# Second attention in 32-bit floats without low halves, and the loads on two DMA queues, in an audio tower on eight cores

**Profiler page.** The page is one execution under the profiler, slowest core; times in us unless marked ns, Lnnn a source line. Parts: engine busy times, 40 slices in busy tenths (PEclk is TensorE's granted clock), DMA queues, the critical chain, the costliest instruction groups (busy, mean ns, idle before and its releaser), DMA issues.

```text
span 106.4 us, 4090 instructions; the slowest of 8 cores (103.6 to 106.4 us)
## 1 busy us (share of the span) xinstructions
PE 94.1 (88%) x1727; PEld 84.3 (79%) x1727; DVE 71.3 (67%) x201; ACT 46.3 (44%) x121; POOL 27.6 (26%) x82
## 2 busy tenths in 40 slices
PE   3965979589999999999999999999969889599990
PEld 3954967389999999999888778898858679499880
DVE  4920005950379974674776999999898599588981
ACT  4000002500479234543457735777395258357430
POOL 6999305000020345000153490060101001001300
PEclk9999999967999999999999999999999999957999
DMA  0899999998993000000000000000000001000104
GB/s 1 247 221 256 268 209 215 231 217 334 223 217 101 6 0 3 0 0 0 0 6 9 0 6 0 6 0 6 6 0 6 6 0 46 0 6 6 37 25 120
DMA packets 3019, 8.09 MB, mean 76 GB/s; under 512 B 346, under 2 KB 1217, under 8 KB 2873
## 3 DMA queue, kind: packets, MB, share of 16 engines
q1 hardware_dynamic: 3001, 7.83, 29.0%
HBM read 7.27 MB, written 0.57 MB: 74 GB/s over the span
## 4 chain that ended last, share of the span: by engine, by line
PE 68%; DMA 14%; DVE 7%; SPq 5%; issue 4%
PE ps L1220 17%; DMA raw<-x 14%; PE ps L1190 11%; PE ps L1445 5%; PE ps L1430 5%; PE ps L1397 4%; PE ps L1356 4%; PE ps L1366 4%; PE ps L1418 3%; PE ps L1244 2%; SPq L406 2%; PE ps L1306 2%; PE ps L1402 2%; PE ps L1307 2%; PE ps L1246 1%
## 5 line engine op out<-in xcount | busy, mean ns | idle before, releaser
L1220 PE MATMUL ps<-w_raw,raw 120*128 120x192 f32 (+3 forms) x144 | 27.5, 344 | 3.3 <-DMA raw<-x 3.3
L1220 PEld LDWEIGHTS ps<-w_raw,raw 120*128 120x128 f32 (+3 forms) x144 | 24.7, 196 | 4.5 <-issue 2.4
L552 POOL TENSOR_TENSOR o<-pvs,rc 110x192 f32<-110x192 f32 x6 | 3.0, 513 | 24.9 <-DVE rc L1025 24.9
L595 ACT ACTIVATE h<-ps 128x192 f32<-128x192 f32 (+1 forms) x6 | 1.9, 324 | 15.8 <-DVE st L887 15.8
L887 DVE BATCH_NORM_STATS2 st<-ps 128x6 f32<-128x192 f32 (+1 forms) x6 | 2.2, 363 | 9.7 <-PE ps L1220 9.7
L595 ACT ACTIVATE v<-ps 46x384 f16<-46x384 f32 (+2 forms) x14 | 5.9, 418 | 3.0 <-PE ps L1402 2.8
L532 POOL TENSOR_TENSOR ve<-mv,eps 128x1 f32<-128x1 f32 (+1 forms) x12 | 2.4, 196 | 18.5 <-DVE mv L889 18.5
L1356 PE MATMUL ps<-x2T,w_qk 128*64 128x92 f16 x240 | 6.5, 204 | 0.5 <-issue 0.5
L534 POOL TENSOR_TENSOR rs<-ve,minus_half 128x1 f32<-128x1 f32 (+1 forms) x12 | 6.6, 551 | 0.9
L595 ACT ACTIVATE p2T<-ps 128x552 f16<-128x552 f32 x8 | 4.9, 630 | 4.4 <-PE ps L1445 3.0
L1397 PE MATMUL ps<-w_v,x2T 128*46 128x96 f16 x160 | 5.8, 207 | 1.0 <-issue 1.0
(11 more groups left out here) (151 smaller groups left out, 225.2 us busy)
## 6 DMA issues: line engine op xcount, KB each, us to landing
raw<-x SPq DMA_DIRECT2D x3, 720.0 KB, 18.0
raw<-x SPq DMA_DIRECT2D x6, 240.0 KB, 7.7
late<-late_in SPq DMA_DIRECT2D x1, 1293.0 KB, 21.5
w_raw<-w_tok_in SPq DMA_DIRECT2D x3, 360.0 KB, 7.2
raw<-x SPq DMA_DIRECT2D x1, 540.0 KB, 25.0
out<-h2b SPq DMA_DIRECT2D x5, 96.0 KB, 1.7
wqk<-wqk_in SPq DMA_DIRECT2D x1, 384.0 KB, 12.0
wv<-wv_in SPq DMA_DIRECT2D x1, 192.0 KB, 12.4
```

The costliest lines, as they stand in the source:

```text
L595: return nc.scalar.activation(out_, in_, ACT.Copy, scale=scale)
L1220: last = mm(bank("tok", t)[0:n, 0:D], raw[rows, x_chunk(t, j)], w_raw[rows, j, :], start=j == 0, stop=j == KC - 1)
```

**Starting point.**

- time, median of 3 executions: 109.04 us (108.48 the fastest)
- the profiled execution's own time: 108.2 us
- span of the profiled core (slowest of 8): 106.4 us
- TensorE matmuls busy: 94.1 us, 88%
- VectorE busy: 71.3 us, 67%
- ScalarE busy: 46.3 us, 44%
- GpSimd busy: 27.6 us, 26%
- loads from HBM: 7.27 MB in all

**Reference program.**

```python
h = tok(x)                                    # einsum('bnf,ef->bne', patches, W) + b, patches (128, 46, 1440)
h = h + attn(layernorm(h))                    # softmax(causal(q @ k.T)) @ v, no scale, width 192
h = h + ffn(layernorm(h))

def ffn(x):                                   # 12 heads of 16, 8 experts of rank 16, top 2
    qkv = x @ W_qkv.T + b_qkv
    probs = softmax(x @ W_gate.T + b_gate)
    dispatch = keep_top_2(probs)
    qkv += sum_n dispatch[n] * (x @ A[n].T) @ B_lora[n].T * 2.0
    q, k, v = split_heads(qkv)
    out = softmax(q @ k.T * 16 ** -0.5) @ v   # no mask: the change acts here
    return out @ W_proj.T + b_proj
```

**Patch.** In the second attention Q, K, the values and the transposed exponentials stay in f32. `ql`, `kl`, `cvl` and `p2l` go; the three f16 products become one f32 product, so a pair of clips has 12 f32 matmuls in `s_` (32 rows, 92 columns) and 12 in `pv` (128 rows, 34 columns) where it had 36 f16 ones each. ScalarE's copies stay, into f32. The loads are dealt out to SyncE's and ScalarE's queues. The order of work of all engines and RING, the order of the PSUM banks, are new.

```diff
-        qs = sb("qs", [P, NUNIT, 2, HT], F16)
-        ks = sb("ks", [P, NUNIT, 2, 2, HT], F16)
-        v2_room = sb("v2", [P, CLIPS * 2 * HEADS * (HD + 1)], F16)
-        v2 = v2_room[:].rearrange("p (a o c j e) -> p a o c j e", a=2, o=2, c=CLIPS, j=PAIRS_OF_HEADS)
+        qs = sb("qs", [P, NUNIT, HT])
+        ks = sb("ks", [P, NUNIT, 2, HT])
+        v2_room = sb("v2", [P, CLIPS * HEADS * (HD + 1)])
+        v2 = v2_room[:].rearrange("p (o c j e) -> p o c j e", o=2, c=CLIPS, j=PAIRS_OF_HEADS)
 
         mx = sb("mx", [P, NPAIR, HEADS])
         df = sb("df", [P, 2, HEADS, NT])
         p2 = sb("p2", [P, 2, HEADS, SLOT])
-        p2T = sb("p2T", [P, 2, 2, PAIRS_OF_HEADS, P], F16)
...
+        def load_w(eng, q):
+            eng.dma_start(w_raw[0:KR, KP * q:KP * (q + 1), :], w_tok_in[:, KP * q:KP * (q + 1), :]).then_inc(s_w[q], 16)
+
+        def load_xp(eng, t, q):
+            if q == 0:
+                eng.wait_ge(s_onerow, 1)
+            eng.dma_start(raw[0:KR, x_part(t, q)], x[:, x_part(t, q)]).then_inc(s_xp[PARTS * t + q], 16)
+
+        def load_bt(eng):
+            eng.dma_start(w_raw[KR:KR + 1, 0, :], b_tok_in).then_inc(s_bt, 16)
...
-            load_bt()
-            load_w(0)
-            load_xp(0, 0)
-            load_xp(1, 0)
-            load_w(1)
-            load_xp(0, 1)
-            load_xp(1, 1)
-            load_w(2)
-            load_xp(0, 2)
-            load_xp(1, 2)
-            load_wqk()
-            load_wv()
-            load_bq()
-            load_x(2)
-            load_x(3)
-            load_late()
-            load_x(4)
-            load_x(5)
+            load_bt(sp)
+            load_w(sp, 0)
+            load_w(sp, 1)
+            load_xp(sp, 1, 1)
+            load_xp(sp, 0, 2)
+            load_wqk(sp)
+            load_x(sp, 3)
+            load_x(sp, 4)
+            load_x(sp, 5)
             store(0)
...
-            def qh(u):
+            def qc(u):
                 act.wait_ge(p_q, u + 1)
-                copy(qs[:, u, 0, :], bank("q", u)[:, 0:HT]).then_inc(s_qh, 1)
-
-            def kh(u):
+                copy(qs[:, u, :], bank("q", u)[:, 0:HT]).then_inc(s_q, 1)
+
+            def kc(u):
                 act.wait_ge(p_k, u + 1)
                 if u == 0:
                     act.wait_ge(s_kmask, 1)
                 for odd in range(2):
-                    nc.scalar.activation(ks[:, u, 0, odd, :], bank("k", u)[:, 0:HT], ACT.Identity, scale=k_mask[:, odd:odd + 1]).then_inc(s_kh, 1)
-
-            def cvh(u):
+                    nc.scalar.activation(ks[:, u, odd, :], bank("k", u)[:, 0:HT], ACT.Identity, scale=k_mask[:, odd:odd + 1]).then_inc(s_k, 1)
+
+            def cvc(u):
                 act.wait_ge(p_cv, u + 1)
                 if u == 0:
                     act.wait_ge(s_v2z, 1)
                 for odd in range(2):
-                    copy(v2_place(u, odd, 0), v2_bank(u, odd), VS / WS).then_inc(s_cvh, 1)
+                    copy(v2_place(u, odd), v2_bank(u, odd), VS / WS).then_inc(s_v2, 1)
 
             def ex2(p):
                 act.wait_ge(s_df, p + 1)
...
-            def p2h(p):
+            def p2c(p):
                 act.wait_ge(p_p, p + 1)
                 if p == 0:
                     act.wait_ge(s_p2z, 2)
                 if p > 1:
                     act.wait_ge(p_pv, p - 1)
-                copy(p2T_used(p, 0), ps_p_used(p)).then_inc(s_p2h, 1)
+                copy(p2T_used(p), ps_p_used(p)).then_inc(s_p2T, 1)
...
+            load_xp(act, 0, 0)
+            load_xp(act, 1, 0)
+            load_xp(act, 0, 1)
+            load_w(act, 2)
+            load_xp(act, 1, 2)
+            load_wv(act)
+            load_bq(act)
+            load_x(act, 2)
+            load_late(act)
...
-            def ql(u):
-                dve.wait_ge(s_qh, u + 1)
-                nc.vector.tensor_tensor(qs[:, u, 1, :], bank("q", u)[:, 0:HT], qs[:, u, 0, :], ALU.subtract).then_inc(s_ql, 1)
-
-            def kl(u):
-                dve.wait_ge(s_kh, 2 * u + 2)
-                for odd in range(2):
-                    low(ks[:, u, 1, odd, :], bank("k", u)[:, 0:HT], ks[:, u, 0, odd, :], k_mask[:, odd:odd + 1], s_kl)
-
-            def cvl(u):
-                dve.wait_ge(s_cvh, 2 * u + 2)
-                for odd in range(2):
-                    low(v2_place(u, odd, 1), v2_bank(u, odd), v2_place(u, odd, 0), VS / WS, s_cvl)
-
             def mx2(p):
...
-            def p2l(p):
-                dve.wait_ge(s_p2h, p + 1)
-                nc.vector.tensor_tensor(p2T_used(p, 1), ps_p_used(p), p2T_used(p, 0), ALU.subtract).then_inc(s_p2l, 1)
...
             def s_(p):
 
                 u, half = p // 2, p % 2
-                pe.wait_ge(s_ql, u + 1)
-                pe.wait_ge(s_kl, 2 * u + 2)
+                pe.wait_ge(s_q, u + 1)
+                pe.wait_ge(s_k, 2 * u + 2)
                 bank_free(pe, "s", p)
                 for c in range(CHUNKS):
-                    for n, (q_part, k_part) in enumerate(SPLIT):
-                        for b, wide in enumerate((SLOT, NT)):
-                            for g in range(2):
-                                rows = slice(SLOT * half + 2 * HD * g, SLOT * half + 2 * HD * (g + 1))
-                                t0 = PT * c + NT * b
-                                last = mm(two_banks("s", p)[SLOT * b:SLOT * b + wide, g, PT * c:PT * (c + 1)],
-                                          qs[rows, u, q_part, t0:t0 + wide], ks[rows, u, k_part, :, t0:t0 + NT], start=n == 0, stop=n == 2)
+                    for b, wide in enumerate((SLOT, NT)):
+                        for g in range(2):
+                            rows = slice(SLOT * half + 2 * HD * g, SLOT * half + 2 * HD * (g + 1))
+                            t0 = PT * c + NT * b
+                            last = mm(two_banks("s", p)[SLOT * b:SLOT * b + wide, g, PT * c:PT * (c + 1)],
+                                      qs[rows, u, t0:t0 + wide], ks[rows, u, :, t0:t0 + NT], start=True, stop=True)
                 last.then_inc(p_s, 1)
...
-                pe.wait_ge(s_cvl, 2 * (p // 2) + 2)
-                pe.wait_ge(s_p2l, p + 1)
+                pe.wait_ge(s_v2, 2 * (p // 2) + 2)
+                pe.wait_ge(s_p2T, p + 1)
                 bank_free(pe, "pv", p)
                 for j in range(PAIRS_OF_HEADS):
-                    for n, (p_part, v_part) in enumerate(SPLIT):
-                        for b, wide in enumerate((SLOT, NT)):
-                            last = mm(pv_heads(p)[SLOT * b:SLOT * b + wide, 2 * j:2 * j + 2, :], p2T[:, p % 2, p_part, j, SLOT * b:SLOT * b + wide],
-                                      v2[:, v_part, :, 2 * p + b, j, :], start=n == 0, stop=n == 2)
+                    for b, wide in enumerate((SLOT, NT)):
+                        last = mm(pv_heads(p)[SLOT * b:SLOT * b + wide, 2 * j:2 * j + 2, :], p2T[:, p % 2, j, SLOT * b:SLOT * b + wide],
+                                  v2[:, :, 2 * p + b, j, :], start=True, stop=True)
...
@@ -1475,117 +1432,117 @@
             tok(2, 0)
             tok(2, 1)
             g_(0)
-            v_(0)
-            v_(1)
+            tok(3, 0)
             tok(2, 2)
             sc(0)
             sc(1)
-            tok(3, 0)
+            v_(0)
+            pt(0)
+            tok(3, 1)
             xt(2)
-            pt(0)
             pt(1)
-            tok(3, 1)
-            av(0)
-            v_(2)
-            g_(1)
-            av(1)
             tok(3, 2)
             tok(4, 0)
+            g_(1)
             tok(4, 1)
+            xt(3)
+            sc(2)
             tok(4, 2)
+            pt(2)
+            v_(1)
+            av(0)
+            tok(5, 0)
+            av(1)
+            xt(4)
+            tok(5, 1)
+            v_(2)
+            g_(2)
+            av(2)
+            v_(3)
+            v_(4)
             yt(0)
-            sc(2)
             yt(1)
-            xt(3)
-            tok(5, 0)
...
```

More of the change, by code:

```diff
@@ L192, in audio_tower @@
         p2 = sb("p2", [P, 2, HEADS, SLOT])
-        p2T = sb("p2T", [P, 2, 2, PAIRS_OF_HEADS, P], F16)
+        p2T = sb("p2T", [P, 2, PAIRS_OF_HEADS, P])
         rc = sb("rc", [P, NPAIR, HEADS])
@@ L281, in audio_tower @@
         p_q = sem("q_done")
-        s_qh = sem("q_high")
-        s_ql = sem("q_low")
+        s_q = sem("q_copied")
         p_k = sem("k_done")
-        s_kh = sem("k_high")
-        s_kl = sem("k_low")
+        s_k = sem("k_copied")
         p_cv = sem("v2_done")
-        s_cvh = sem("v2_high")
-        s_cvl = sem("v2_low")
+        s_v2 = sem("v2_copied")
         s_h2b = sem("h2b_ready")
@@ L296, in audio_tower @@
         p_p = sem("p2_transposed")
-        s_p2h = sem("p2T_high")
-        s_p2l = sem("p2T_low")
+        s_p2T = sem("p2T_copied")
         p_pv = sem("attn2_done")
@@ L314, in audio_tower @@
                  "yt": (s_x2l, lambda n: n + 1), "ga": (s_ad, lambda n: TILES_BY[n]), "at": (s_adl, lambda n: n + 1),
```

(397 more changed lines are left out.)

**Estimate beforehand.** TensorE was taken to bound the kernel from 21.6 to about 102 us. The sum was 109.0 - 3 - 0.7 + 2.5 + 1 - 1 = 107.8 us, range 104.0 to 111.5.

**Outcome.** Run time went up by 4.2%.

| | before | after |
|---|---|---|
| median of all executions beside each other | 109.87 us | 115.61 us |
| executions that the ratio rests on | 108.48, 109.04 us | 113.2, 113.47 us |
| ratio after to before | | 1.042 (95% interval 1.030 to 1.055) |
| TensorE records, span of core 2 | 1727, 104.6 us | 1535, 111.4 us |
| VectorE busy, core 2 | 71.2 us | 56.4 us |

The change made the kernel 4.2% slower.

The account below looks back on a forecast made before the run.

Parts of the forecast that it names:

- with equal shares: Start, two load queues: third tile of x lands after 4.4 MB instead of 3.8, up to 2.9 us later; 1 us taken.
- the DMA as a whole: Loads: DMA was already over 90% busy, so two queues would barely move the end.
- the price of the f32 products: TensorE, second attention: pair's scores 0.47 us against 0.49, values' loads 1.1 against 0.68; up to 3.4 us more, 2.5 taken.
- what the f32 attention gives back: Low halves off VectorE: about 3 us from TensorE's gaps, plus 0.7 us from one low half in the tail's chain.
- VectorE's relief: Some 15 us of low halves leave VectorE, mostly beside TensorE's path; savings of 3 and 0.7 us counted.
- a wait of 1.29 us: TensorE's gap ahead of a pair's scores, counted among the gaps that taking low halves off VectorE can give back.
- the new orders: Order of work before 60 us: should fill gaps, 1 us less.
- the strongest way to a loss: Small f32 products not side by side or loads double, third tile 2.9 us late: about 111.5 us; slower by over 2%: 0.21.

**Why the prediction was wrong.**

I forecast 107.8 us, a gain of 1%, and the kernel became 4.2% slower, 113.2 and 113.47 us against 108.48 and 109.04, outside my range.

**The main cause: the loads on two queues bring the third tile of x seven us later.** TensorE could start on it at 28.6 us instead of 21.6. Undoing only the loads brought the changed kernel from 113.3 to 105.7 us, and the third tile's products started at 20.4 to 22.4 us instead of 28.1 to 29.5; putting only the loads into the kernel before raised it from 107.9 to 117.4 us. The rest of the change is a gain of 2.2 us (107.9 to 105.7), which the loads turn into a loss of 4.6.

**The step that failed: the third tile would land, "with equal shares", when 4.4 MB had moved instead of 3.8, up to 2.9 us late, of which I took 1.** I gave the two queues equal bytes. They took equal turns by packet: from 15 to 20 us each sent 161 packets, but SyncE's queue moved 0.90 MB of the fourth and fifth tile in rows of 6 KB and ScalarE's only 0.25 MB, mostly in rows of 1.5 and 2 KB, of what stood ahead of the third tile. In all 5.6 MB had moved by 25 us and 6.5 when the third tile could be used at 28.6. Counted in the same way it was 4.4 MB in the kernel before, so the tile came 2.1 MB later and not 0.6. The Trainium skill says the same of a DMA engine (DMA: Bandwidth & Descriptors, "Queues, rings and completion order"): it goes round the queues that have work, one packet at a time. The 161 packets on either side agree; as a packet of the profile is one row here, they show equal turns and not how many rows a turn has. Holding the fourth tile back until the third had landed, still on two queues, let the third tile's products start at 20.7 to 23.6 us on the eight cores. That shows the cause of the late landing. It took only about 2 us off the kernel (110.58 and 111.63 us), as TensorE then waited up to 3.0 us for the fourth tile and the slowest core ran at half clock in the end; on a core without such a stretch the span fell from 111.4 to 101.9 us.

**Left out: the clock.** My sum had no term for it. TensorE stood idle for 2.8 us ahead of the second tile's last part and 3.0 us ahead of the third tile, and was then granted 1.2 GHz instead of 2.4. The third tile's first 16 records took 5.49 us instead of 2.87. With products of the identity put into these waits they took 2.77 us, though the kernel gained nothing by it (114.27 us), since the filling ran past the landing. From the third tile to the end cores 0 to 3 needed 81.0 to 82.8 us, against 80.2 to 80.9 with the loads undone and 79.2 to 80.8 with the waits filled. By that the clock has, as an estimate, 1 to 2 us of the loss.

**Right: the DMA as a whole.** I said that two queues would barely move the end of the loads, since the engines were over 90% busy. They were done at about 31 us instead of 33. It did not help: what counted here was when the third tile landed, not when the last load did.

**Right in sum, but not in its parts: the price of the f32 products.** I took 2.5 us more for TensorE, all of it from the values: the scores were to take 0.47 us a pair and the values up to 1.1. The scores take 0.62 us instead of 0.49 and the values 0.82 instead of 0.68, 0.27 us a pair, 2.2 us for eight. That the sum came so near is luck, as the two errors cancel. The f32 products do run side by side: one after another, at 78 ns a record by my reckoning, the 24 records of the scores would take 1.9 us.

**Half right: what the f32 attention gives back.** I counted 3.7 us for VectorE's relief, 1.2 net. The f32 attention alone gave 2.7 us net (105.1 against 107.9 us), and the reason was another. With VectorE still making all low halves, and TensorE waiting for them, 2.3 us of gain stayed (105.7 against 107.9 us). So some 14 us less work on VectorE are worth about half a microsecond, no more than the spread of the executions. What went away are TensorE's waits marked issue, in which it waited for no other engine: 2.0 to 3.7 us a core before, none on six cores and 0.7 and 1.0 us on two with the f32 attention, which has 192 matmul records and as many weight loads fewer. I had read exactly such a wait of 1.29 us as one for VectorE. In the kernel before each of the 35 waits of this kind ends 1.2 to 1.6 us after a 16 KB packet of instructions has landed, so TensorE seems to have waited for its own instructions to arrive. That their smaller number made the waits vanish fits all runs but was not isolated.

**Wrong: the new orders.** I took 1 us of gain. The changed kernel with the old loads took 105.7 us in the mean, the kernel before with the f32 attention alone, in the old orders, 105.1: no gain that can be seen.

**The other side of the forecast.** I named 111.5 us as the strongest way to a loss, by f32 products that do not run side by side or whose loads cost double, and a third tile 2.9 us late. The side was right. The first reason was not, and the tile came 7 us late.

**What to carry to other kernels.**

Where DMA is the bound at the start, as in this kernel, splitting the loads over two queues is above all a change of order: what is needed first competes with whatever heads the other queue, packet by packet, so long rows push back short ones. Keep one queue in the order of use, or let the other one start only when the first needs have landed. And ask what an engine's idle time is put down to: a gap marked as issue was not closed here by relieving another engine, and the instruction queue's packets are worth laying beside it.

**What the hardware showed that was not expected.**

- Two queues of equal packet counts moved 0.90 and 0.25 MB in the same 5 us.
- TensorE's issue waits add up to 2.0 to 3.7 us a core in the kernel before, and no other engine was waited for in them. The profile's page of before counts 14 packets of 16 KB on the instruction queue, that of after 12. The 35 waits last 0.2 to 1.3 us, and each ends 1.2 to 1.6 us after one of these packets has landed. The Trainium skill (Runtime: NRT & Kernel Launch, "Instruction fetch mechanics") has the sequencer fetch its next block while it runs the current one, at a cost mostly hidden. Most packets of the traces agree, as no wait follows them; the 35 waits would be the part that is not hidden, but no run shows this by a change of the transfer alone.
- An idle time of 2.8 us was followed by a stretch at half clock. With the fourth tile held back the slowest core had such a stretch late as well (0.56 of full clock from 90 to 100 us) with TensorE fully busy, for which I have no cause.
